# Decoder chain in float32: layout of the output projection's moving operand, and where the second sequence's loads and the value staging stand

## The diff under test

Three edits. (1) The values get four staging tiles instead of two, the other two being the tiles `m2` that the rotary step used until then. (2) SyncE loads only sequence 0 ahead in the first block; sequence 1's queries, new keys and pages are issued at the start of the attention block, after the wait for all value stores. (3) The split attention output `o_hi`, `o_lo` is laid out as [REP, BATCH, SEQ] instead of [BATCH, REP, SEQ], so that the 512 moving columns of a matmul are adjacent; the input `o_in` keeps its layout.

```diff
--- before.py
+++ after.py
@@ -172,7 +172,7 @@
         "k_in": [sem(f"k_in{n}") for n in range(2)],
         "k_gathered": [sem(f"k_gathered{n}") for n in range(2)],
         "v_in": [sem(f"v_in{n}") for n in range(2)],
-        "v_out": [sem(f"v_out{n}") for n in range(2)],
+        "v_out": [sem(f"v_out{n}") for n in range(4)],
         "idx_v_done": sem("idx_v_done"), "idx_k_done": sem("idx_k_done"), "gather_go": sem("gather_go"),
     }
 
@@ -251,7 +251,7 @@
         assert BATCH * HPT * SEQ == NPP * HK * PSIZE
         stage = [kv["k"][n][:, 0:NPP, :, :].rearrange("p a h k -> p (a h k)")
                  .rearrange("p (b h s) -> p b h s", b=BATCH, h=HPT) for n in range(2)]
-        v_st = [m1[:, n, :] for n in range(2)]
+        v_st = [m1[:, 0, :], m1[:, 1, :], m2[:, 0, :], m2[:, 1, :]]
 
 
 
@@ -338,7 +338,7 @@
                 for n in range(2 * TILES):
                     tile, col = n % TILES, n // TILES * BANK
                     sp.wait_ge(v_copied, n + 1)
-                    sp.dma_start(s["v"][tile * P:tile * P + P, col:col + BANK], v_st[n % 2]).then_inc(v_out[n % 2], 16)
+                    sp.dma_start(s["v"][tile * P:tile * P + P, col:col + BANK], v_st[n % 4]).then_inc(v_out[n % 4], 16)
                     if n == 1:
                         store(PAIRS * 2 - 1, 1)
                     if n == LATE:
@@ -347,13 +347,13 @@
                         sp.wait_ge(tab_in, 16)
 
                     b, i = (n - LATE) // steps, (n - LATE) % steps
-                    if n >= LATE and b < 2:
+                    if n >= LATE and b < 1:
                         if i == 0:
                             load_new(sp, s, kv, b, b)
                         for j in range((i - 1) * BY_STEP, min(i * BY_STEP, KLOAD)):
                             if j >= 0:
                                 load_page(sp, a, t, kv, b, b, j)
-                assert 2 * steps + LATE <= 2 * TILES
+                assert steps + LATE <= 2 * TILES
 
             @block.tensor
             def _(pe):
@@ -485,8 +485,8 @@
                         copy_out(QK_STEPS + j - E_LAG, STEPS + j - E_LAG, PAIRS - 1)
 
                     act.wait_ge(v_mm, j + 1)
-                    wait(act, v_out[j % 2], j // 2 * 16)
-                    nc.scalar.activation(v_st[j % 2], bank(ps, V_BANKS[j % len(V_BANKS)]), ACT.Copy).then_inc(v_copied, 1)
+                    wait(act, v_out[j % 4], j // 4 * 16)
+                    nc.scalar.activation(v_st[j % 4], bank(ps, V_BANKS[j % len(V_BANKS)]), ACT.Copy).then_inc(v_copied, 1)
                     if 0 <= j - SPLIT_AT < CH:
                         split(PAIRS, 1, j - SPLIT_AT)
 
@@ -730,8 +730,8 @@
                                  o[n][:, :, :]).then_inc(o_st[n], 16)
 
 
-                for n in range(2):
-                    sp.wait_ge(kv["v_out"][n], TILES * 16)
+                for n in range(4):
+                    sp.wait_ge(kv["v_out"][n], TILES // 2 * 16)
 
                 def body(it, first, last):
                     for n in range(2):
@@ -740,9 +740,11 @@
 
                             sp.wait_ge(k_lo_done, (b - 1) * HK)
                             sp.wait_ge(q_lo_done, (b - 1) * HK)
+                        if not first or n == 1:
                             load_new(sp, s, kv, b, n)
                             for j in range(KLOAD):
                                 load_page(sp, a, t, kv, b, n, j)
+                        if not first:
 
                             sp.wait_ge(pv_done, (b - 1) * HK)
                         sp.dma_start(vn[n][0:SEQ, :], s["v"][bass.ds(b * SEQ, SEQ), :]).then_inc(vn_in[n], 16)
@@ -978,8 +980,8 @@
         w, o = wo["w"], wo["o"]
         w_hi = [sb(f"w_out_hi{n}", [P, REP, HID], F32R) for n in range(2)]
         w_lo = [sb(f"w_out_lo{n}", [P, REP, HID], F32R) for n in range(2)]
-        o_hi = [sb(f"o_hi{n}", [P, BATCH, REP, SEQ], F32R) for n in range(2)]
-        o_lo = [sb(f"o_lo{n}", [P, BATCH, REP, SEQ], F32R) for n in range(2)]
+        o_hi = [sb(f"o_hi{n}", [P, REP, BATCH, SEQ], F32R) for n in range(2)]
+        o_lo = [sb(f"o_lo{n}", [P, REP, BATCH, SEQ], F32R) for n in range(2)]
         hi_done, lo_done, used, added = sem("wo_hi"), sem("wo_lo"), sem("wo_used"), sem("wo_added")
         HALVES = TOK // BANK
         PER_K = HALVES * REP
@@ -1023,7 +1025,7 @@
                                     cols = slice(c * P, c * P + P)
                                     mm = product3(nc, bank(ps, c * HALVES + h),
                                                   (w_hi[n][:, r, cols], w_lo[n][:, r, cols]),
-                                                  (o_hi[n][:, seqs(h), r, :], o_lo[n][:, seqs(h), r, :]),
+                                                  (o_hi[n][:, r, seqs(h), :], o_lo[n][:, r, seqs(h), :]),
                                                   first and n == 0 and r == 0, last and n == 1 and r == REP - 1)
                             mm.then_inc(used, 1)
 
@@ -1046,7 +1048,7 @@
                             for r in range(REP):
                                 if h == 0:
                                     nc.scalar.activation(w_hi[n][:, r, :], w[n][:, r, :], ACT.Copy)
-                                nc.scalar.activation(o_hi[n][:, seqs(h), r, :], o[n][:, seqs(h), r, :], ACT.Copy)\
+                                nc.scalar.activation(o_hi[n][:, r, seqs(h), :], o[n][:, seqs(h), r, :], ACT.Copy)\
                                   .then_inc(hi_done, 1)
 
                 body(0, True)
@@ -1063,8 +1065,8 @@
                                 dve.wait_ge(hi_done, (it * 2 + n) * PER_K + h * REP + r + 1)
                                 if h == 0:
                                     nc.vector.tensor_tensor(w_lo[n][:, r, :], w[n][:, r, :], w_hi[n][:, r, :], ALU.subtract)
-                                nc.vector.tensor_tensor(o_lo[n][:, seqs(h), r, :], o[n][:, seqs(h), r, :],
-                                                        o_hi[n][:, seqs(h), r, :], ALU.subtract).then_inc(lo_done, 1)
+                                nc.vector.tensor_tensor(o_lo[n][:, r, seqs(h), :], o[n][:, seqs(h), r, :],
+                                                        o_hi[n][:, r, seqs(h), :], ALU.subtract).then_inc(lo_done, 1)
 
                 body(0)
                 with dve.Fori(1, HK // 2) as it:
```

## What the kernel has to compute

```python
q = einsum('bsd,ed->bse', x, Wq); k = einsum(..., Wk); v = einsum(..., Wv)   # 32 query heads, 8 key heads, D = 128
q = rope(rmsnorm(q, q_norm_w), pos); k = rope(rmsnorm(k, k_norm_w), pos)
kc = k_cache[block_table]; vc = v_cache[block_table]        # 16 pages of 32 keys for each sequence
scores = einsum('bqhd,bkhd->bhqk', q, concat(kc, k)) * SCALE, masked by cached length
o = einsum('bhqk,bkhd->bqhd', softmax(scores), concat(vc, v))
x = x + einsum('bse,de->bsd', o, Wo)
...
x = x + mlp_lora(x); x = x + lora2(x); x = x + lora3(x)
```

## Where the time went without the edit

| | |
|---|---|
| median of three runs | 1525.52 us (1525.24 to 1526.2) |
| the profiled execution's own time | 1526.0 us |
| its span | 1524.2 us |
| busy PE / PEld / DVE / ACT / POOL | 95% / 85% / 68% / 60% / 47% |
| mean granted clock | 0.988 |
| value copies (ACT L489) | x16, first at 286.5 us, last at 337.2 us |
| idle before them, ended by the stores `v_scratch<-m` | 35.4 us, 12 times |
| first step of the attention block on ACT, DMA issue and POOL | 343.5 us |
| idle on PE in attention for `v_pages` | 2.0 us, once |
| output projection, first to last matmul | 1001.6 to 1185.8 us |
| idle on PE in it | 3.8 us, once, at its start |

### Its profile

One profiled execution on the slowest core, in us unless ns is written; L12 is line 12 of the kernel. 1 busy time (PEld: TensorE's weight loads), 2 busy tenths in 40 slices (PEclk: granted clock), 3 DMA queues, 4 the chain that ended last, 5 costly groups with the idle time before them and its releaser, 6 DMA issues. The chain is left out here.

```text
span 1524.2 us, 31472 instructions
## 1 busy us (share of the span) xinstructions
PE 1454.4 (95%) x9132; PEld 1292.2 (85%) x9132; DVE 1029.0 (68%) x2333; ACT 909.7 (60%) x2158; POOL 721.1 (47%) x1009
## 2 busy tenths in 40 slices
PE   5999999969999999999999999989999999999998
PEld 3878888848999999999999999977777788778886
DVE  8989999408999999989999998843322323243324
ACT  5878888617888888878888887742320322123221
POOL 6656565437778777777778777410000022000100
PEclk8999999988999999999999999999999999999999
DMA  5224242585888988888888888675210433432311
GB/s 160 84 84 164 84 161 115 153 271 172 286 284 288 289 284 278 274 260 274 285 284 287 290 285 261 253 287 207 86 79 1 152 113 111 142 115 70 97 55 50
DMA packets 191453, 284.80 MB, mean 187 GB/s; under 512 B 15649, under 2 KB 151073, under 8 KB 185378
## 3 DMA queue, kind: packets, MB, share of 16 engines
q1 hardware_dynamic: 163490, 184.15, 36.8%
q0 software_dynamic: 27904, 99.90, 19.0%
HBM read 239.95 MB, written 44.04 MB: 186 GB/s over the span
## 5 line engine op out<-in xcount | busy, mean ns | idle before, releaser
L839 PE MATMUL ps<-probs_t,v_pages 128*128 128x128 f32 x2048 | 271.4, 276 | 2.0 <-DMA v_pages<-in_v_rows,v_rows_now 2.0
L890 ACT ACTIVATE probs<-probs,low 128x544 f32<-128x544 f32 x256 | 192.1, 750 | 114.9 <-DVE low L934 112.5
L839 PEld LDWEIGHTS ps<-probs_t,v_pages 128*128 128x128 f32 x2048 | 249.0, 192 | 5.8 <-DMA v_pages<-in_v_rows,v_rows_now 2.3
L927 DVE TENSOR_TENSOR k_lo<-k_pages,k_hi 128x576 fp32r<-128x576 f32 x256 | 198.0, 774 | 57.3 <-ACT k_hi L867 57.3
L114 PE MATMUL ps<-k_hi,q_lo 128*128 128x272 f32 x512 | 171.7, 335 | 26.3 <-DVE k_lo L927 17.5
L934 DVE CUSTOM_DVE_ANT_0 probs<-ps,mask 128x544 f32<-128x544 f32 x256 | 182.9, 715 | 0.0
L921 DVE TENSOR_SCALAR probs<-probs,inv 128x544 f32<-128x544 f32 x256 | 150.4, 588 | 37.8 <-PE ps L116 4.0
L114 PE MATMUL ps<-w_qkv_hi,x_lo 128*128 128x512 f32 x384 | 161.3, 420 | 14.1 <-POOL w_qkv_lo L597 8.6
L867 ACT ACTIVATE k_hi<-k_pages 128x576 fp32r<-128x576 f32 x256 | 170.6, 667 | 5.7 <-PEq L294 5.7
L215 POOL DMA_INDIRECT v_pages<-in_v_rows,v_rows_now x128 | 130.9, 1023 | 58.5 <-issue 32.2
L202 POOL DMA_INDIRECT k_pages<-in_k_pages,k_rows_now x128 | 130.6, 1020 | 55.1 <-issue 29.2
(11 more groups left out here) (135 smaller groups left out, 3246.3 us busy)
## 6 DMA issues: line engine op xcount, KB each, us to landing
k_pages<-in_k_pages SPq DMA_DIRECT2D x384, 128.0 KB
q_scratch<-k_pages SPq DMA_DIRECT2D x8, 2048.0 KB, 7.3
q<-q_scratch SPq DMA_DIRECT2D x32, 512.0 KB
o_scratch<-o_t SPq DMA_DIRECT2D x32, 512.0 KB
o_in<-o_scratch SPq DMA_DIRECT2D x16, 1024.0 KB, 8.9
w_qkv<-in_w_qkv SPq DMA_DIRECT2D x11, 1024.0 KB, 8.9
w_gu<-in_w_gu SPq DMA_DIRECT2D x22, 512.0 KB, 3.9
k_pages<-k_scratch SPq DMA_DIRECT2D x64, 128.0 KB
```

The source lines that it names most:

```text
L839: nc.tensor.matmul(dst, vg[n][:, c, h * D:h * D + D], pt[b][:, c, :], start=(c == 0), stop=False)
L890: nc.scalar.activation(p[:, :], p[:, :], ACT.Exp, bias=low[b][:, 0:1], scale=-1.0, accum_out=tot[b][:, :]).then_inc(exp_done, 1)
L927: nc.vector.tensor_tensor(k_lo[j % RING][:, :, :], kg[n][:, :, h, :], k_hi[j % RING][:, :, :], ALU.subtract)\
```

## Timing with the edit

The edit saved 1.0% of the run time.

The changed kernel takes 1509.2 us (median of four runs, 1508.0 to 1513.58) against 1525.86 us for the kernel before beside it: ratio 0.9896, 95% interval 0.9875 to 0.9917, a gain of 16.7 us. The profiled execution is the slowest of the four (span 1511.7 us), 12.5 us shorter than the one of before.

What follows compares the result with a forecast made beforehand. The prediction took TensorE, 95% busy, to set the end almost everywhere. From 1525.5 us it subtracted 9 us at the entry to attention and 8.5 us in the output projection: 1508 us, range 1502 to 1515.

Steps and rivals of the forecast that it cites:

- The value stage: Before attention: with four staging tiles TensorE's 3.92 us stall goes, with about 1 us of slower clock: 5 us gain.
- The gap before the first scores: Entry to attention: twelve fewer page issues on SyncE cut TensorE's 12.56 us idle to some 3.5 us, gaining 9 us.
- The wait for the second sequence: Inside attention: the second sequence's pages, started only after all value stores, cost a new wait of about 5 us.
- Net at the boundary: Value stage and entry to attention together: 14 us of gains against a new wait of about 5 us, net 9 us.
- The projection: Output projection: adjacent moving columns bring matmuls from 239 to 228 ns; 768 matmuls at 11 ns less give 8.5 us.

## Afterwards

### Why the prediction was right

It named the right mechanisms and the time came within 1.2 us of it (1508 predicted, 1509.2 measured, from 1525.86). That it came so close is partly luck: several of its terms were off by about 1 us in either direction, and the attention block lost time that it did not have.

**The main cause.** The gain has two sources. One is at the entry to attention: the first scores start at 328.2 us instead of 345.0, or, counted from the first value copy, 42.9 us after it instead of 58.5, 15.6 us less. Of these, 4.0 us in one profile and 6.0 us in another are given back at the second sequence, and more further on. In the kernel before, TensorE stood there for 12.56 us, although the last load of the first sequence had landed at 325.1 us, because SyncE was still issuing the second sequence's key pages, and all engines meet at the end of the block. ScalarE's first step of the attention block starts 0.5 us after SyncE's last issue ended, before the change (342.98 and 343.46) and after it (326.16 and 326.64). With only these loads moved the gap was 3.01 us, the first scores came 9.7 us earlier and the kernel took 0.9955 [0.9928, 0.9982] of the time before; the rest of the 15.6 us needs the four staging tiles. The second source is the output projection: its 768 matmuls went from 239 to 227 ns apart, and the stage from 184.2 to 176.5 us. With only the layout changed the stage took the same 176.5 us, and the kernel 0.9922 [0.9887, 0.9958] of the time before, 9 us less by the medians. Of a whole gain of 16.7 to 19.5 us, about half is therefore the projection, although the entry to attention has the larger share where it arises.

**The value stage: TensorE's stall for a value copy goes, and "about 1 us of the slower clock" with it, "5 us".** Right in kind; it was 6.1 us. With four staging tiles alone the last product started 39.5 us after the first value copy instead of 45.6. The stall was 3.92 us, and behind it the granted clock was 0.50 from 316.95 to 320.37 us, which at half speed is some 1.7 us (an estimate) and not 1; in the changed kernel it is 1.00 there. The copies do not simply follow the products, as the prediction had it: ScalarE still waits 18.2 us for stores (35.4 before). But it no longer falls so far behind that TensorE runs out of PSUM banks.

**The gap before the first scores, "12.56 us become 3.5".** Measured 3.00 us. The term was put at 9 us; it was 9.5. The step from "SyncE issues until 342.98 us" to "that is what ends the block" was the right reading. The releaser shown for TensorE was DVE's `k_lo`, which is only the last link: `k_lo` waits for `k_hi`, and `k_hi` for the end of the block. With four staging tiles but the loads where they were, the gap grew to 15.10 us, since the products finished earlier and SyncE did not.

**The wait for the second sequence, "about 5 us".** Measured 4.0 us in the start of that sequence (ScalarE's wait for the pages: 4.31 us), and 6.0 us in another execution of the changed kernel (wait 5.04 us). The clock has a part in this: behind the wait it was 0.50 for 3.4 us in the first case and 6.8 us in the second. With half of the pages issued in the first block again, one behind each value store, the wait was still 2.6 us and the attention block began 5.9 us later, so issued in this way they gain nothing. In that run the last page was issued 7.9 us before the step that needed it, against 2.6 us in the changed kernel, while the value gathers were issued beside it. The Trainium skill, page "DMA: Bandwidth & Descriptors", section "Issuing engines are not separate DMA queues", says that transfers started by different engines run on the same 16 DMA engines and interleave; by that, loads are no safer for being issued from a queue of their own, and the trace agrees: the last page landed at 350.02 us and the last value gather, issued by GpSimd, at 350.46. No run took the gathers away, so their share in the 7.9 us was not isolated.

**Net at the boundary, "9 us".** It was 15.6 - 4.0 = 11.6 us in one execution and, counted in the same way, 9.3 us in a second one. So the forecast is 0.3 to 2.6 us too small. The gain before the second sequence was 15.3 to 15.6 us and not 14, and the price of the wait 4 to 6 us. Alone, four tiles and moved loads brought 3.6 and 9.7 us at the first scores, so about 2 us come only with both.

**The projection: 768 matmuls at 11 ns less, "8.5 us".** The stage became 7.7 us shorter. The price was read from two stages of the kernel before with the same matmul shape, one with adjacent columns (228 ns) and one with runs of 32 columns 512 bytes apart (239 ns), in the stretch where TensorE waits for nothing. The change brought the second to the first: over the whole stage at full clock the starts are 238.0 ns apart before and 226.7 ns after, which over 768 matmuls is 8.7 us. The missing 1 us is the clock at the start of the stage. It was 0.50 there for 3.4 us in the kernel before and for 5.3 us in the changed one. With four staging tiles alone and with the loads moved alone, both with the old layout, it was 0.50 for 5.7 and 6.2 us, and the stage took 185.2 and 185.4 us. With adjacent columns for the low part alone, which one in three matmuls moves, the stage was 2.8 us shorter, about a third.

**What was left out of the sum.** The terms as measured give 11.6 + 7.7 = 19.3 us in one profile and 9.3 + 7.7 = 17.0 us in the other, and the medians 16.7 us in one comparison and 19.5 us in another. In the profiled execution the attention block lost 8.1 us more than before in four places (1.4 us at sequence 16, 6.7 us at 23 to 25), at three of which ScalarE waited for key pages. In a second profile of the same kernel those were not there, and 3.7 us stood at sequence 7 instead. They vary with the execution. Ahead of the projection the two profiles are therefore only 4.5 and 4.7 us earlier than before; both are the slowest run of their kernel's four. The block's DMA engines are busy 0.8 to 0.9 of the time in nearly every stretch of 20 us, and a sequence's pages take SyncE about 13 of its 20 us, so there is little slack for a late transfer. Whether the later start of the loads makes such waits more frequent stays open. Behind the second sequence, and against the kernel before, three executions with the loads moved lost 3.7 to 8.3 us in the attention block, one with half of them moved 1.6 us and three others with the old loads -0.1 to 2.9 us, which points that way; but the times of the kernel before also spread, from 1522 to 1541 us in one comparison.

### What to carry to other kernels

An engine that only issues transfers can end a stage: where all engines meet, look for the last DMA issue as well as for the last arithmetic, and keep loads for the second item out of the block that the first one waits for. Two edits at one boundary should be measured alone and together, since the one that is not last shows little by itself: four staging tiles alone brought 3.6 of 6.1 us. The price of a strided moving operand can be read without an experiment if another stage runs the same shape with adjacent columns. When two executions of a stage are compared, the time that each spent at the lower clock belongs in the sum: here it was 1 us of 8.7.

### What the runs showed of the hardware

- A matmul with 512 moving columns of four-byte data in runs of 32, with 512 bytes from run to run, started 239 ns after the one before it, and 227 to 228 ns after it with adjacent columns, at a granted clock of 1.00 in both. That is 16 runs for 11 to 12 ns. The Trainium skill, page "SBUF — State Buffer", section "Door 1: The DMA port swizzle", says that accesses within a 16-byte line go at full bandwidth and each crossing to a new line pays. Both layouts here read whole lines and as many of them, so by that alone they would cost the same; the measurement decides, and the long stride costs about 5%.
- The granted clock was 0.50 in the stretch after the entry in both kernels, from 345.0 (and before) to 351.1 us after 12.56 us of idle time, and from 330.0 to 336.8 us after 3.00 us of it, so a gap four times shorter did not spare the slower clock (1.2 GHz). It only moved it: after the short gap the first scores still ran at 1.00 for 1.8 us.
- One value store and one page in turn took SyncE 1.6 us, of which its DMA queue shows 0.8 us. In the program the page's number is loaded into a register ahead of each page's issue; that this fills the other 0.8 us was not tested.
